# Making the squares and the fp16 high halves of q and k on ScalarE instead of GpSimd, in a fused attention and MoE block

## The chip, the cores and the metric

The kernel runs on one core of a Trainium2 chip. The metric is the device time in microseconds of one execution of the whole program; the time before is the median of three runs. TensorE, VectorE, ScalarE and GpSimd each work through their own list of instructions in order and meet only through semaphores; SyncE issues the DMAs. In the profile they are PE (with PEld for its weight loads), DVE, ACT, POOL and SP.

## The reference

The input is x of shape (8, 512, 128): eight batches of 512 tokens of 128 features. Cut to what matters:

```python
h = layernorm(x) * (1 + ca) + sa                  # ca, sa, ga, ... per batch, from silu(c) @ wmod
h = rmsnorm(h, norm_w)
q, k, v = split(h @ Wq), split(h @ Wk), split(h @ Wv)      # 16 heads of 64
q = q / max(norm(q), 1e-12) * (q_gamma + 1) * 8            # norm over the 64 of a head
k = k / max(norm(k), 1e-12) * (k_gamma + 1) * 8
sim  = tanh(q @ k.T / 50) * 50 / 8
attn = softmax(sim)                                        # 512 x 512 for each head
x = x + ga * (attn @ v) @ Wo
h = layernorm(x) * (1 + cb) + sb
x = x + gb * (routed_experts(h) + shared_experts(h))       # 16 experts, top 4, plus a shared pair
```

So every batch needs the sum of squares of every head's q and k at every token, and q and k scaled by its inverse root. The kernel then splits the normalised q and k into an fp16 high half and an fp16 remainder (the low half), so that fp16 matmuls keep nearly fp32 accuracy.

## The kernel before, in words

All work is cut into **slots**. A slot (b, h) is head h of batch b, and s = 16 b + h counts them; there are 128 heads, and a few slots before and after for what leads and what trails. Every engine has a function `slot(b, h)` that writes its instructions of a slot in a fixed order, and `run` calls it for the batches -1, 0 and 1, then in a hardware loop for 2 to 5, then for 6 and 7 and a short tail. No scheduler takes part: the order on each engine is the order in that function, and `wait_ge` on semaphores ties the engines together.

In slot (b, h) the stages work on different heads. Steps on q and k come in pieces: a piece a holds 128 tokens of the q and k of four heads (128 partitions x 512 values), and there is one piece for each slot.

- Piece s + 12: TensorE projects it into a PSUM bank (M6, named M in the profile), and ScalarE copies it to `qk` (L508).
- Piece s + 11: GpSimd squares it into the single buffer `sq` (L427), VectorE sums the squares of each head (L990), GpSimd multiplies the k half by gamma (L431). In the first batches (up to piece 26) ScalarE makes the squares instead, right after its copy and from PSUM (L513).
- In the slots with h = 0, 4, 8, 12, called norm slots here, VectorE turns 32 sums for each token into inverse roots by some ten small dependent steps (L916 to L924); it carries the last of them over into the next slot and copies the result to `hn` (L1115).
- Piece s + 7: GpSimd scales it by `hn` (L457), rounds it to fp16 into `qks` (L462, the high half) and subtracts that from the fp32 value (L466, the low half). `qks` has two buffers, taken in turn.
- Piece s + 5: TensorE transposes both halves, eight 128 x 128 transposes (L647), and ScalarE copies the result to `QK` (L499). The code waits for `qlo_rdy` of that piece, that is for the low half, which GpSimd made two slots before.
- Head s + 1: TensorE makes the scores (L613, L614), and ScalarE takes the tanh in two halves (L480).
- Head s: ScalarE takes the exponential (L489), GpSimd copies it to fp16 (`ph`, L438), VectorE makes the remainder (`pl` = `pr` - `ph`, L1019). Head s - 1: TensorE multiplies by v (L628 to L630), VectorE divides by the sums (L1030, L1032).
- Piece s + 8 of v: TensorE projects it into the same PSUM bank, ScalarE copies the high half (`Vh`, L530), VectorE makes the remainder (`Vl`, L1001).
- The experts of batch b - 1 run in the slots h = 6 to 14, one of nine tiles in each. TensorE makes gate and up in two halves (L590 to L592, `gate_up`), ScalarE takes their tanh (L572, `gate`), VectorE multiplies (L1047, L1053), then multiplies with the spread routing weights (L1015). The bank M7 is used by all of this in turn.

ScalarE's order in a slot is: gate tanh of the first half, L499, exponential of the second half of head s (L489), L508, gate tanh of the second half, first tanh of the scores (L480), `Vh` (L530), second tanh (L480), in odd slots a copy of the attention output (L555), first half of the next exponential (L489). GpSimd's is: L427, L431, L438, L457, L462, L466. On TensorE the transposes L647 stand near the start of the slot: in even slots ahead of the first half of `gate_up`, in odd slots behind it. VectorE's order is: first gate half, L990, root steps, second gate half, `Vl`, L1015, `pl`, division.

Of the kernel before, what the change touches and what calls it, by code (L numbers as in the profile page):

```python
# [29 lines left out]
ALU = mybir.AluOpType  # L30
# [6 lines left out]
NT = SEQ // P  # L37
# [16 lines left out]
LN_EPS = 1e-5  # L54
RMS_EPS = 1.1920928955078125e-07
NORM_MIN = 1e-12
SQUARES_ACT = HEADS + 11
RING = 2 * GH
UPPER = -4096
ROUTE_SCALE = 2.5  # L60
# [6 lines left out]
def block_kernel(nc, x, wqkv, wo, wg, wu, wd, wr, gq, gk, nw, ebias, cT, wmod, out):  # L67
    ctx = ExitStack()
    with ctx:
# [255 lines left out]
        hQ_rdy = sem("hQ_rdy")  # L325
        h2_split = sem("h2_split")
        sqa_d = sem("sqa_d")
        sq_d = sem("sq_d")
        kg_d = sem("kg_d")
        qn_d = sem("qn_d")  # L330
        qhi_d = sem("qhi_d")
# [12 lines left out]
        def live(b, h, ahead=0):  # L344

            return not isinstance(b, int) or 0 <= HEADS * b + h + ahead < LAST

        def act_squares(b):

            return isinstance(b, int) and b < 1  # L350

        def batch(b):
            return not isinstance(b, int) or 0 <= b < NB
# [33 lines left out]
        with nc.Block() as block:  # L387
# [24 lines left out]
            @block.gpsimd  # L412
            def _(pool):
                def slot(b, h):
                    i, s = h % GH, HEADS * b + h
                    if live(b, h, 11):

                        par, g, t = ((h + 11) // GH) % 2, (h + 11) % HEADS // GH, (h + 11) % NT
                        a = s + 11
                        hold(pool, qk_ev, a + 1)  # L420
                        if first(b, 0) and a == 0:
                            pool.wait_ge(gam_rdy, 1)
                        if act_squares(b):
                            pool.wait_ge(sqa_d, a + 1)
                        else:
                            hold(pool, ss_rdy, a)
                            nc.gpsimd.tensor_tensor(sq[:], qk[:, par, t].rearrange("p r n -> p (r n)"),  # L427
                                                    qk[:, par, t].rearrange("p r n -> p (r n)"),
                                                    ALU.mult).then_inc(sq_d, 1)
                            pool.wait_ge(sq_d, a + 1 - SQUARES_ACT)  # L430
                        nc.gpsimd.tensor_tensor(qk[:, par, t, 1], qk[:, par, t, 1], gam[:, GW * g:GW * g + GW],  # L431
                                                ALU.mult).then_inc(kg_d, 1)
                    if live(b, h):

                        hold(pool, exp_d, 2 * s + 2)
                        if not isinstance(b, int) or s >= 2:
                            hold(pool, o_ps, s - 1)
                        nc.gpsimd.tensor_scalar(ph[:, h % 2].rearrange("p a q -> p (a q)"),  # L438
                                                pr[:, h % 2].rearrange("p a q -> p (a q)"),
                                                1.0, 0.0, ALU.mult, ALU.add).then_inc(phi_d, 1)  # L440
                    if h == 3 and batch(b + 1):

                        if live(b, h, 12):
                            hold(pool, qk_ps, HEADS * b + h + 13)
                        pool.wait_ge(hQ_up, b + 2)
                        nc.gpsimd.tensor_tensor(hQ[1][:], aux[:], upQ, ALU.subtract).then_inc(hQ_rdy, 1)
                    if h == 5 and batch(b - 1):

                        pool.wait_ge(h2_up, b)
                        nc.gpsimd.tensor_tensor(h2[1][:], h2T[:], up2, ALU.subtract).then_inc(h2_split, 1)  # L450
                    if live(b, h, 7):

                        par, t, a = ((h + 7) // GH) % 2, (h + 7) % NT, s + 7
                        pool.wait_ge(hn_rdy, (GROUPS * b + (h + 7) // GH) + 1)
                        pool.wait_ge(kg_d, a + 1)
                        v = qk[:, par, t].rearrange("p r (h d) -> p (r h) d", d=DH)
                        nc.gpsimd.tensor_tensor(v, v, hn[:, t * 2 * GH:(t + 1) * 2 * GH].unsqueeze(2)  # L457
                                                .to_broadcast((P, 2 * GH, DH)), ALU.mult).then_inc(qn_d, 1)
                        hold(pool, qn_d, a + 1)
                        if live(b, h, 5):  # L460
                            hold(pool, t_ps, s + 5 + 1)
                        nc.gpsimd.tensor_scalar(qks[:, (h + 7) % 2, :, 0, :],  # L462
                                                qk[:, par, t].rearrange("p r (h d) -> p (r h) d", d=DH),
                                                1.0, 0.0, ALU.mult, ALU.add).then_inc(qhi_d, 1)
                        pool.wait_ge(qhi_d, a + 1)
                        nc.gpsimd.tensor_tensor(qks[:, (h + 7) % 2, :, 1, :],  # L466
                                                qk[:, par, t].rearrange("p r (h d) -> p (r h) d", d=DH),
                                                qks[:, (h + 7) % 2, :, 0, :], ALU.subtract).then_inc(qlo_rdy, 1)
                run(pool, slot)

            @block.scalar
            def _(act):
# [18 lines left out]
                def slot(b, h):  # L491
# [10 lines left out]
                    if live(b, h, 12):  # L502

                        par, a = ((h + 12) // GH) % 2, s + 12
                        act.wait_ge(qk_ps, a + 1)
                        if not isinstance(b, int) or a >= 8:
                            act.wait_ge(qlo_rdy, a - 8 + 1)
                        nc.scalar.activation(qk[:, par, i].rearrange("p r n -> p (r n)"), proj_banks(b)[0][:],  # L508
                                             ACT.Copy).then_inc(qk_ev, 1)
                        if isinstance(b, int) and a < SQUARES_ACT:  # L510
                            if a:
                                act.wait_ge(ss_rdy, a)
                            nc.scalar.activation(sq[:], proj_banks(b)[0][:], ACT.Square).then_inc(sqa_d, 1)  # L513
                    if h == 3 and batch(b + 1):

                        act.wait_ge(hQ_up, b + 2)
# [4 lines left out]
                    if tile:  # L521
                        gate(b, tile, 1)
                    tanh(b, h, 0)
                    if live(b, h, 8):

                        g, a = (h + 8) % HEADS // GH, s + 8
                        act.wait_ge(v_ps, a + 1)
                        if h == 8:
                            act.wait_ge(rV_rdy, b + 2)
                        nc.scalar.activation(Vh[:, i, GH * g:GH * g + GH, 0:DH],  # L530
                                             proj_banks(b)[1][:, 0:GW].rearrange("p (h d) -> p h d", d=DH), ACT.Copy,
                                             scale=rV[:, i:i + 1]).then_inc(v_ev, 1)
                    if tile == 0:
                        gate(b, tile, 1)
                    tanh(b, h, 1)
                    if h == 4 and batch(c):

                        act.wait_ge(x2_ps, b)
                        nc.scalar.activation(h2T[:], M7[:], ACT.Identity, scale=modC[:, 4:5],
                                             bias=modC[:, 3:4]).then_inc(h2_rdy, 1)  # L540
# [44 lines left out]
            def _(pe):  # L585
# [47 lines left out]
                def slot(b, h):  # L633
# [38 lines left out]
                    if live(b, h, 12):  # L672
# [4 lines left out]
                            pe.wait_ge(hQ_rdy, b + 2)  # L677
                        if first(b, 0):
                            if live(b, h, 11):
                                pe.wait_ge(sqa_d, s + 12)  # L680
                        elif live(b, h, 5):
                            pe.wait_ge(t_ev, s + 5 + 1)
                        elif live(b, h, 7):
                            pe.wait_ge(v_evac, s + 8)
                        elif live(b, h, 11):
                            pe.wait_ge(qk_ev, s + 12)
# [8 lines left out]
                    if live(b, h, 8):  # L695
# [4 lines left out]
                        if first(b, 0):  # L700
                            if live(b, h, 7):
                                pe.wait_ge(v_evac, s + 8)
                        elif live(b, h, 12):
                            pe.wait_ge(qk_ev, s + 13)
                            if isinstance(b, int) and s + 12 < SQUARES_ACT:
                                pe.wait_ge(sqa_d, s + 13)
                        elif live(b, h, 5):
                            pe.wait_ge(t_ev, s + 6)
                        mm3(proj_banks(b)[1][:, 0:GW], part(hV, slice(i * P, (i + 1) * P)),
# [174 lines left out]
            def _(dve):  # L884
# [71 lines left out]
                def slot(b, h):  # L956
# [26 lines left out]
                    if live(b, h, 11):  # L983

                        par, t = ((h + 11) // GH) % 2, (h + 11) % NT
                        if act_squares(b):
                            dve.wait_ge(sqa_d, s + 11 + 1)
                        else:
                            dve.wait_ge(sq_d, s + 11 + 1 - SQUARES_ACT)
                        V.tensor_reduce(ss[:, par, t, :], sq[:].rearrange("p (h d) -> p h d", d=DH),  # L990
                                        AX_X, ALU.add).then_inc(ss_rdy, 1)
                    between(b, h, 1)
# [325 lines left out]
```

## Time and profile before

| | us |
|---|---|
| median of 3 runs | 1417.48 |
| lowest, highest run | 1409.81, 1418.35 |
| span of the profiled execution | 1408.9 |
| DVE busy | 1156.9 (82%) |
| PE busy | 1053.4 (75%) |
| POOL busy | 990.1 (70%) |
| ACT busy | 859.5 (61%) |

No other time is known of the profiled execution than its span, which is within 1 us of the lowest run and 8.6 us below the median. No engine is busy throughout, so shares of busy time do not say what sets the end; slots have to be followed one by one. A slot is read off the list of instructions in order of time: it begins on ScalarE where L499 starts. The page gives 128 of these, and 8 batches of 16 slots fill nearly all of the span. The chain that ended last on the page reaches back only some microseconds, to the tail after the last head, and says nothing of the steady part.

### The profile page before, as it was taken

What the parts mean: (1) busy time and instruction counts of PE and PEld (TensorE: products, weight loads), DVE (VectorE), ACT (ScalarE), POOL (GpSimd) and SP (SyncE); (2) the same over time, 40 slices, a digit from 0 to 9 for tenths busy, and PEclk for the clock granted to TensorE, in tenths of its full rate; (3) what the DMA queues carried; (4) which work ended last, traced back from release to release, by engine and by line L of the source; (5) the groups of instructions that cost most, each with busy time, mean ns of one, the idle gap of its engine ahead of it and who ended that gap; (6) DMA issues with size and microseconds to landing.
All of it is one profiled execution on the core that took longest, in us unless ns stands there. A gap on an engine that the chain in (4) does not pass through costs nothing. (4 is left out here: it accounts for less than half of the span.)

```text
span 1408.9 us, 29317 instructions
## 1 busy us (share of the span) xinstructions
PE 1053.4 (75%) x10662; PEld 745.3 (53%) x10662; DVE 1156.9 (82%) x2125; ACT 859.5 (61%) x1172; POOL 990.1 (70%) x773
## 2 busy tenths in 40 slices
PE   3567778578786887778786778868877688777867
PEld 2444455466555664556554565546645466455544
DVE  5877789998789878998879987998879888688656
ACT  1477886556765766667656667657655576566621
POOL 2687888758986778778777688867778667775210
PEclk9989999889998999999998999989988899889988
DMA  4010001000010001000010000100010000000000
GB/s 166 5 34 16 16 17 31 16 1 17 16 39 16 17 12 30 16 16 17 17 40 16 2 16 19 39 16 17 3 30 16 16 16 17 19 13 16 16 16 7
DMA packets 19675, 30.43 MB, mean 22 GB/s; under 512 B 2112, under 2 KB 14400, under 8 KB 19392
## 3 DMA queue, kind: packets, MB, share of 16 engines
q1 hardware_dynamic: 19520, 28.40, 7.3%
q8 instruction: 92, 1.51, 0.5%
q14 instruction: 63, 0.52, 0.1%
HBM read 9.52 MB, written 2.10 MB: 8 GB/s over the span
## 5 line engine op out<-in xcount | busy, mean ns | idle before, releaser
L438 POOL TENSOR_SCALAR ph<-pr 128x2048 f16<-128x2048 f32 x128 | 248.2, 1939 | 260.1 <-ACT pr L489 259.8
L1019 DVE TENSOR_TENSOR pl<-pr,ph 128x2048 f16<-128x2048 f32 x128 | 316.7, 2474 | 4.2 <-POOL ph L438 4.2
L489 ACT ACTIVATE pr<-pr 128x1024 f32<-128x1024 f32 x256 | 270.4, 1057 | 0.0
L480 ACT ACTIVATE pr<-S 128x1024 f32<-128x1024 f32 x256 | 261.3, 1024 | 4.5 <-DVE pl L1019 4.5
L628 PE MATMUL O<-Vh,ph 128*128 128x65 f16 x2048 | 224.0, 203 | 3.3 <-DVE O_sb L1032 3.3
L629 PE MATMUL O<-Vl,ph 128*128 128x64 f16 x2048 | 223.0, 201 | 0.0
L630 PE MATMUL O<-Vh,pl 128*128 128x65 f16 x2048 | 222.7, 202 | 0.0
L466 POOL TENSOR_TENSOR qks<-qk,qks 128x512 f16<-128x512 f32 x128 | 210.2, 1642 | 10.7
L613 PE MATMUL S<-QK 128*128 128x512 f16 x512 | 206.9, 404 | 1.7 <-DMA KS<-QK 1.7
L614 PE MATMUL S<-QK,KS 128*128 128x512 f16 x512 | 204.3, 399 | 0.0
L628 PEld LDWEIGHTS O<-Vh,ph 128*128 128x128 f16 x2048 | 199.9, 103 | 7.8 <-DVE pl L1019 4.3
L629 PEld LDWEIGHTS O<-Vl,ph 128*128 128x128 f16 x2048 | 201.3, 104 | 4.8 <-issue 1.4
L499 ACT ACTIVATE QK<-M 128x1024 f16<-128x1024 f16 x128 | 130.9, 1023 | 118.1 <-PE M L647 115.7
L630 PEld LDWEIGHTS O<-Vh,pl 128*128 128x128 f16 x2048 | 200.7, 103 | 0.0
L457 POOL TENSOR_TENSOR qk<-qk,hn 128x512 f32<-128x512 f32 x128 | 140.1, 1095 | 13.8 <-DVE hn L1115 13.3
L462 POOL TENSOR_SCALAR qks<-qk 128x512 f16<-128x512 f32 x128 | 130.3, 1018 | 25.3 <-POOL qk L457 19.4
L427 POOL TENSOR_TENSOR sq<-qk 128x512 f32<-128x512 f32 x101 | 135.9, 1345 | 9.8 <-DVE ss L990 9.8
L572 ACT ACTIVATE xh<-M 128x256 f32<-128x256 f32 x126 | 48.4, 384 | 150.8 <-PE M L592 145.5
L647 PE MATMUL M<-ident,qks 128*128 128x128 f16 x1024 | 83.8, 228 | 65.8 <-DVE Vl L1001 52.4
L990 DVE TENSOR_REDUCE ss<-sq 128x8 f32<-128x512 f32 x128 | 87.0, 680 | 55.0 <-POOL sq L427 52.4
L431 POOL TENSOR_TENSOR qk<-qk,gam 128x256 f32<-128x256 f32 x128 | 110.3, 862 | 22.5 <-ACT sq L513 7.4
L647 PEld LDWEIGHTS M<-ident,qks 128*128 128x128 f16 x1024 | 67.5, 103 | 85.9 <-issue 56.4
(202 smaller groups left out, 2475.4 us busy)
## 6 DMA issues: line engine op xcount, KB each, us to landing
KS<-QK SPq DMA_DIRECT2D x64, 256.0 KB, 3.6
x_in<-in_x SPq DMA_DIRECT2D x8, 256.0 KB, 2.9
x<-in_x SPq DMA_DIRECT2D x8, 256.0 KB, 3.5
out<-hb SPq DMA_DIRECT2D x8, 256.0 KB, 2.6
pr<-in_wqkv SPq DMA_DIRECT2D x1, 1536.0 KB, 7.0
OT<-in_wg SPq DMA_DIRECT2D x1, 576.0 KB, 10.9
OT<-in_wu SPq DMA_DIRECT2D x1, 576.0 KB, 11.8
wd_sb<-in_wd SPq DMA_DIRECT2D x1, 576.0 KB, 12.8
```

The source lines that it names most:

```text
L438: nc.gpsimd.tensor_scalar(ph[:, h % 2].rearrange("p a q -> p (a q)"), pr[:, h % 2].rearrange("p a q -> p (a q)"), 1.0, 0.0, ALU.mult, ALU. ...
L457: nc.gpsimd.tensor_tensor(v, v, hn[:, t * 2 * GH:(t + 1) * 2 * GH].unsqueeze(2) .to_broadcast((P, 2 * GH, DH)), ALU.mult).then_inc(qn_d, 1)
L466: nc.gpsimd.tensor_tensor(qks[:, (h + 7) % 2, :, 1, :], qk[:, par, t].rearrange("p r (h d) -> p (r h) d", d=DH), qks[:, (h + 7) % 2, :, 0, ...
L480: nc.scalar.activation(pr[:, k, 2 * u:2 * u + 2, :], S[u][:], ACT.Tanh, scale=QSCALE * QSCALE / SOFTCLAMP).then_inc(tanh_d, 1)
L489: nc.scalar.activation(half, half, ACT.Exp, scale=SOFTCLAMP * DH ** -0.5).then_inc(exp_d, 1)
L613: mm(S[u][:, a, :], QK[:, 1, r, ks], QK[:, 0, r, :], start=True, stop=False)
L614: last = mm(S[u][:, a, :], KS[:, r, ks], QK[:, 0, r, :], start=False, stop=True)
L628: mm(o, ph[:, k % 2, t, qs], Vh[:, t, k, :], start=(t == 0), stop=False)
L629: mm(o[:, 0:DH], ph[:, k % 2, t, qs], Vl[:, t, k, :], start=False, stop=False)
L630: last = mm(o, pl[:, k % 2, t, qs], Vh[:, t, k, :], start=False, stop=(t == NT - 1))
L647: last = nc.tensor.transpose(T16[:, n, :], qks[:, (h + 5) % 2, n].rearrange("p a d -> p (a d)"), ident16[:])
L1019: V.tensor_tensor(pl[:, h % 2], pr[:, h % 2], ph[:, h % 2], ALU.subtract).then_inc(plo_rdy, 1)
```

## The change

ScalarE takes over two operations from GpSimd, with a new place in the order of each. The squares of piece s + 12 are made behind the first tanh, in every batch, and from `qk` in SBUF. The high half is now that of piece s + 6 and is made by ScalarE behind the second tanh, once GpSimd's scaling of that piece (done in the slot before) is there. GpSimd keeps the low half, now of piece s + 6, and waits for ScalarE's high half of the same slot. TensorE's transposes stay where they were, on piece s + 5.

```diff
@@ gpsimd, slot
                         a = s + 11
-                        hold(pool, qk_ev, a + 1)
...
-                        if act_squares(b):
-                            pool.wait_ge(sqa_d, a + 1)
-                        else:
-                            hold(pool, ss_rdy, a)
-                            nc.gpsimd.tensor_tensor(sq[:], qk[:, par, t].rearrange("p r n -> p (r n)"),
-                                                    qk[:, par, t].rearrange("p r n -> p (r n)"),
-                                                    ALU.mult).then_inc(sq_d, 1)
-                            pool.wait_ge(sq_d, a + 1 - SQUARES_ACT)
+                        hold(pool, sqa_d, a + 1)
                         nc.gpsimd.tensor_tensor(qk[:, par, t, 1], qk[:, par, t, 1], gam[:, GW * g:GW * g + GW],
                                                 ALU.mult).then_inc(kg_d, 1)
...
                                                 .to_broadcast((P, 2 * GH, DH)), ALU.mult).then_inc(qn_d, 1)
-                        hold(pool, qn_d, a + 1)
-                        if live(b, h, 5):
-                            hold(pool, t_ps, s + 5 + 1)
-                        nc.gpsimd.tensor_scalar(qks[:, (h + 7) % 2, :, 0, :],
+                    if live(b, h, 6):
+
+                        par, t, a = ((h + 6) // GH) % 2, (h + 6) % NT, s + 6
+                        pool.wait_ge(qhi_d, a + 1)
+                        nc.gpsimd.tensor_tensor(qks[:, (h + 6) % 2, :, 1, :],
                                                 qk[:, par, t].rearrange("p r (h d) -> p (r h) d", d=DH),
-                                                1.0, 0.0, ALU.mult, ALU.add).then_inc(qhi_d, 1)
-                        pool.wait_ge(qhi_d, a + 1)
-                        nc.gpsimd.tensor_tensor(qks[:, (h + 7) % 2, :, 1, :],
-                                                qk[:, par, t].rearrange("p r (h d) -> p (r h) d", d=DH),
-                                                qks[:, (h + 7) % 2, :, 0, :], ALU.subtract).then_inc(qlo_rdy, 1)
+                                                qks[:, (h + 6) % 2, :, 0, :], ALU.subtract).then_inc(qlo_rdy, 1)
@@ scalar, slot
                                              ACT.Copy).then_inc(qk_ev, 1)
-                        if isinstance(b, int) and a < SQUARES_ACT:
-                            if a:
-                                act.wait_ge(ss_rdy, a)
-                            nc.scalar.activation(sq[:], proj_banks(b)[0][:], ACT.Square).then_inc(sqa_d, 1)
...
                     tanh(b, h, 0)
+                    if live(b, h, 12):
+
+                        par, a = ((h + 12) // GH) % 2, s + 12
+                        act.wait_ge(qk_ev, a + 1)
+                        if not isinstance(b, int) or a:
+                            act.wait_ge(ss_rdy, a)
+                        nc.scalar.activation(sq[:], qk[:, par, i].rearrange("p r n -> p (r n)"),
+                                             ACT.Square).then_inc(sqa_d, 1)
...
                     tanh(b, h, 1)
+                    if live(b, h, 6):
+
+                        par, t, a = ((h + 6) // GH) % 2, (h + 6) % NT, s + 6
+                        act.wait_ge(qn_d, a + 1)
+                        if live(b, h, 4):
+                            act.wait_ge(t_ps, a - 1)
+                        nc.scalar.activation(qks[:, (h + 6) % 2, :, 0, :],
+                                             qk[:, par, t].rearrange("p r (h d) -> p (r h) d", d=DH),
+                                             ACT.Copy).then_inc(qhi_d, 1)
@@ tensor and vector: waits only
-                                pe.wait_ge(sqa_d, s + 12)
+                                pe.wait_ge(qk_ev, s + 12)
...
-                            if isinstance(b, int) and s + 12 < SQUARES_ACT:
-                                pe.wait_ge(sqa_d, s + 13)
...
-                        if act_squares(b):
-                            dve.wait_ge(sqa_d, s + 11 + 1)
-                        else:
-                            dve.wait_ge(sq_d, s + 11 + 1 - SQUARES_ACT)
+                        dve.wait_ge(sqa_d, s + 11 + 1)
```

ScalarE's list in an odd slot with experts, from the copy of the transposes on. Before:

```order
L499 ACTIVATE QK<-M 128x2x4x128 [waits t_ps]
L489 ACTIVATE pr<-pr 128x1024 [waits tanh_d]
L508 ACTIVATE qk<-M 128x512 [waits qlo_rdy,qk_ps]
L572 ACTIVATE xh<-M 128x256 [waits gu_rd,gu_ps]
L480 ACTIVATE pr<-S 128x1024 [waits plo_rdy,s_ps]
L530 ACTIVATE Vh<-M,rV 128x4x64 [waits v_ps]
L480 ACTIVATE pr<-S 128x1024 [waits s_ps]
L555 ACTIVATE OT<-M 128x512 [waits ot_ps]
L489 ACTIVATE pr<-pr 128x1024 [waits tanh_d]
```

The same stretch of the changed kernel:

```order
L482 ACTIVATE QK<-M 128x2x4x128 [waits t_ps]
L472 ACTIVATE pr<-pr 128x1024 [waits tanh_d]
L491 ACTIVATE qk<-M 128x512 [waits qlo_rdy,qk_ps]
L568 ACTIVATE xh<-M 128x256 [waits gu_rd,gu_ps]
L463 ACTIVATE pr<-S 128x1024 [waits plo_rdy,s_ps]
L509 ACTIVATE sq<-qk 128x512 [waits ss_rdy,qk_ev]
L517 ACTIVATE Vh<-M,rV 128x4x64 [waits v_ps]
L463 ACTIVATE pr<-S 128x1024 [waits s_ps]
L529 ACTIVATE qks<-qk 128x8x64 [waits t_ps,qn_d]
L551 ACTIVATE OT<-M 128x512 [waits ot_ps]
L472 ACTIVATE pr<-pr 128x1024 [waits tanh_d]
```

The squares stand ahead of `Vh`, and the high half (`qks`) stands between the second tanh and the copy of `OT`.

GpSimd's list of one slot of the hardware loop, before:

```order
L427 TENSOR_TENSOR sq<-qk 128x512 [waits qk_ev,ss_rdy]
L430 REGISTER_ALU
L431 TENSOR_TENSOR qk<-qk,gam 128x256 [waits sq_d]
L361 ISA
L438 TENSOR_SCALAR ph<-pr 128x2048 [waits exp_d,o_ps]
L457 TENSOR_TENSOR qk<-qk,hn 128x512 [waits kg_d,hn_rdy]
L462 TENSOR_SCALAR qks<-qk 128x8x64 [waits qn_d,t_ps]
L466 TENSOR_TENSOR qks<-qk,qks 128x8x64 [waits qhi_d]
```

And in the changed kernel:

```order
L417 TENSOR_TENSOR qk<-qk,gam 128x256 [waits sqa_d]
L355 ISA
L424 TENSOR_SCALAR ph<-pr 128x2048 [waits exp_d,o_ps]
L443 TENSOR_TENSOR qk<-qk,hn 128x512 [waits kg_d,hn_rdy]
L449 TENSOR_TENSOR qks<-qk,qks 128x8x64 [waits qhi_d]
```

Two of six operations are gone, and the last one waits on a semaphore that is now ScalarE's.

## Rows read from the trace of the kernel before

**Rows 1.** Groups of instructions: line, engine, shapes, count | busy us, mean ns | idle before.
```profile
L466 POOL TENSOR_TENSOR qks<-qk,qks 128x512 f16<-128x512 f32 x128 | 210.2, 1642 | 10.7
L427 POOL TENSOR_TENSOR sq<-qk 128x512 f32<-128x512 f32 x101 | 135.9, 1345 | 9.8 <-DVE ss L990 9.8
...
L517 ACT ACTIVATE hQ<-hj 128x512 fp32r<-128x512 f32 x8 | 5.0, 627 | 20.0 <-DVE hj L1154 20.0
```

**Rows 2.** Timeline of ScalarE, slot h = 10, batch 3: start us, us, instruction, idle before.
```profile
649.13 1.02 ACT L499 ACTIVATE QK<-M 128x1024 f16<-128x1024 f16 x1
...
653.23 0.48 ACT L530 ACTIVATE Vh<-M,rV 128x256 f16<-128x256 f32 x1
653.60 1.02 ACT L480 ACTIVATE pr<-S 128x1024 f32<-128x1024 f32 x1
654.50 1.06 ACT L489 ACTIVATE pr<-pr 128x1024 f32<-128x1024 f32 x1
...
656.48 1.02 ACT L499 ACTIVATE QK<-M 128x1024 f16<-128x1024 f16 x1
```

**Rows 3.** Timeline of VectorE in the same slot.
```profile
653.74 0.48 DVE L1001 SCALAR_TENSOR_TENSOR Vl<-M,rV,Vh 128x256 f16<-128x256 f32 x1 [0.45 <-ACT Vh L530]
...
654.73 2.70 DVE L1019 TENSOR_TENSOR pl<-pr,ph 128x2048 f16<-128x2048 f32 x1
```

**Rows 4.** Timeline of GpSimd: low half beside `pl` (slot 10), and alone (slot 12).
```profile
655.38 3.08 POOL L466 TENSOR_TENSOR qks<-qk,qks 128x512 f16<-128x512 f32 x1
...
672.70 1.19 POOL L466 TENSOR_TENSOR qks<-qk,qks 128x512 f16<-128x512 f32 x1
```

**Rows 5.** Timeline of TensorE at the start of slot h = 10.
```profile
647.00 0.61 PE L647 MATMUL M<-ident,qks 128*128 128x128 f16 x8
647.85 0.38 PE L590 MATMUL M<-h,wg_sb 128*128 128x256 f32 x1 [0.24 <-ACT OT L555]
```

**Rows 6.** Timeline of ScalarE: starts of slots h = 1, 2, 3, 4, 7, 8, 12, 13 and the next 0.
```profile
553.79 1.02 ACT L499 ACTIVATE QK<-M 128x1024 f16<-128x1024 f16 x1 [5.88 <-PE M L647]
...
562.14 1.02 ACT L499 ACTIVATE QK<-M 128x1024 f16<-128x1024 f16 x1 [1.48 <-PE M L647]
...
570.72 1.02 ACT L499 ACTIVATE QK<-M 128x1024 f16<-128x1024 f16 x1 [1.14 <-PE M L647]
...
580.25 1.02 ACT L499 ACTIVATE QK<-M 128x1024 f16<-128x1024 f16 x1 [2.66 <-PE M L647]
...
617.88 1.02 ACT L499 ACTIVATE QK<-M 128x1024 f16<-128x1024 f16 x1 [0.49 <-PE M L647]
...
628.59 1.02 ACT L499 ACTIVATE QK<-M 128x1024 f16<-128x1024 f16 x1
...
665.46 1.02 ACT L499 ACTIVATE QK<-M 128x1024 f16<-128x1024 f16 x1
...
679.41 1.02 ACT L499 ACTIVATE QK<-M 128x1024 f16<-128x1024 f16 x1
...
704.37 1.02 ACT L499 ACTIVATE QK<-M 128x1024 f16<-128x1024 f16 x1 [2.49 <-PE M L647]
```

**Rows 7.** Timeline of VectorE: `pl` in the slots h = 2, 3 and 7.
```profile
569.45 3.04 DVE L1019 TENSOR_TENSOR pl<-pr,ph 128x2048 f16<-128x2048 f32 x1
...
579.15 2.28 DVE L1019 TENSOR_TENSOR pl<-pr,ph 128x2048 f16<-128x2048 f32 x1
...
624.94 2.40 DVE L1019 TENSOR_TENSOR pl<-pr,ph 128x2048 f16<-128x2048 f32 x1
```

**Rows 8.** Timeline of VectorE: sums of squares in h = 0, 4, 12; a root step in 12.
```profile
543.98 0.69 DVE L990 TENSOR_REDUCE ss<-sq 128x8 f32<-128x512 f32 x1 [2.86 <-POOL sq L427]
...
589.38 0.67 DVE L990 TENSOR_REDUCE ss<-sq 128x8 f32<-128x512 f32 x1
...
668.03 0.69 DVE L990 TENSOR_REDUCE ss<-sq 128x8 f32<-128x512 f32 x1 [1.42 <-POOL sq L427]
...
668.98 1.76 DVE L916 TENSOR_SCALAR nt_<-nx 128x32 int32<-128x32 int32 x1
```

More of the change, by code:

```diff
@@ L56 @@
 NORM_MIN = 1e-12
-SQUARES_ACT = HEADS + 11
 RING = 2 * GH
@@ L327, in block_kernel @@
         sqa_d = sem("sqa_d")
-        sq_d = sem("sq_d")
         kg_d = sem("kg_d")
@@ L346, in live @@
             return not isinstance(b, int) or 0 <= HEADS * b + h + ahead < LAST
-        def act_squares(b):
-            return isinstance(b, int) and b < 1
         def batch(b):
```

## The prediction, made before the changed kernel was run

> **What bounds the kernel now.** The page's busy shares come first, and they name no bound: VectorE, the busiest engine, idles for a sixth of the span. The costliest groups come next [rows 1]. They show GpSimd's low half at 1642 ns on the mean and its squares at 1345 ns, and these means must hold waits inside, because the same low half takes 1.19 us in one place and 3.08 us in another [rows 4]. So I read one slot on every engine in order of time, slot h = 10 of batch 3 [rows 2, 3, 4]. ScalarE's slot runs from 649.13 to 656.48, 7.35 us, with hardly a gap in the second part. VectorE waits 0.45 us for `Vh`, makes `Vl`, multiplies the expert tile (L1015), and starts `pl` at 654.73. GpSimd's low half starts at 655.38, inside `pl`, and ends at 658.46. `pl` ends at 657.43, so the low half ends 1.03 us after it: it stood still until `pl` was through and then ran as it runs alone. That costs nothing today, since TensorE needs this low half only two slots on.
>
> At the pair VectorE and GpSimd, the rows thus show a lock that is held for a whole instruction and not a shared rate. The Trainium skill ("SBUF — State Buffer", section "Who interferes with whom") says the same of a VectorE instruction with two SBUF inputs and a GpSimd instruction that reads SBUF: whichever issues first has the shared read interface, and the other blocks fully. By a proportional share instead, the low half would end by twice its 1.19 us, some 0.5 us earlier than by the lock, and each slot below would be shorter by that; the trace agrees with the lock.
>
> **What the change removes.** GpSimd loses the squares and the high half, about 1.0 and 0.6 us a slot. VectorE's sums no longer wait for squares of the same slot: 2.86 us in slot 0, 1.42 us in slot 12 [rows 8]. In slot 12 a root step, L916, took 1.76 us although it handles 32 values, because GpSimd's `ph` had just begun; 1.4 us earlier it gets in ahead of `ph`. I take slot 0 shorter by 2.5 (bounds 0 and 2.9) and slot 12 by 2.3 (1.4 to 3.0). Slots 4, 5, 6 and 8 gain from fewer GpSimd instructions between the root and routing steps, but in slot 4 ScalarE's squares must now wait for L990, which stands 9.13 us behind the slot's start (580.25 to 589.38) [rows 6, 8], and everything behind them on ScalarE waits too. I take 1 us of gain for the four together, with bounds from 4 of gain to 2 of loss. Relief in all: 5.8 us a batch.
>
> **What it adds.** Two ScalarE operations of 512 values a slot. The trace has no such square from SBUF, so I take the copy of the same shape from SBUF, 627 ns [rows 1]. Consecutive ScalarE instructions overlap by 0.1 (`Vh` runs 0.48, the next starts 0.37 later) [rows 2], so each moves what is behind it by 0.53.
>
> **What it moves.** This decides. TensorE's transposes in slot s + 1 need the low half of piece s + 6, which is now made in slot s, behind ScalarE's high half, which is behind the second tanh. Slack of two slots has become none, and a closed ring comes up: transposes, L499, exponential, `qk`, first tanh, squares, `Vh`, second tanh, high half, low half, transposes of the next slot. With `Vh` at t on ScalarE, from slot 10 [rows 2, 3]:
> - The low half is ready at t + 0.37 + 0.90 + 0.63 + 0.05 for the handover = t + 1.95.
> - `pl` starts at t + 1.50 (653.23 to 654.73), 0.45 us before. So `pl` gets in first and the low half stands behind it.
> - `pl` alone is 2.28 [rows 7], and the low half ends 1.03 later.
>
> The slot then lasts 4.10 (649.13 to `Vh` at 653.23) + 0.53 + 1.50 + 2.28 + 1.03 = 9.44 us to the end of the low half, and 0.7 more for the transposes (0.61 [rows 5]) and two handovers: **10.15 us**. Where the next slot is even and has a tile, TensorE does the transposes, then `gate_up`, and ScalarE the gate tanh, all ahead of L499: 649.13 - 647.00 less the 0.24 waited [rows 2, 5] is 1.9 in place of 0.65, so **11.4 us**. In a slot without a tile L1015 is missing and `pl` starts about 0.55 earlier: **9.6 us**.
>
> Slots that are set by this ring:
> - h = 7, 11, 13 at 11.4, h = 10, 14 at 10.15, h = 15, 1, 2, 3 at 9.6: 92.9 us.
> - VectorE starts `pl` late in three of them anyway [rows 6, 7]. Slot 2: 7.31 behind the start where the ring gives 5.6, so +1.7. Slot 7: 7.06 + 0.53 for 6.13, +1.5. Slot 3: 8.43 for 5.6, +2.8 if `pl` is first and +1 if the low half is, since both are ready at nearly one time; +1.9 taken.
> - Together 98.0 us. Before they took 26.46 (h = 1 to 3) + 10.71 (h = 7) + 7.35 + 8.98 (h = 10, 11) + 24.96 (h = 13 to 15) = 78.5 [rows 2, 6]. Loss 19.5.
> - Slot 9 lies on the edge between the two orders: 0 or 2.1, +1 taken.
>
> The loss is 20.5 us a batch, the net 20.5 - 5.8 = **14.7 us**. Batches 1 to 6 carry it in full. Batch 0 has no tiles and batch 7 runs out of pieces, and I count each as a half: 7 x 14.7 = 103 us. On the profiled execution that is 1408.9 + 103 = 1512. The median of the runs is 8.6 us above that execution, so the prediction for a median is 1417.5 + 103 = **1520 us**, 7% slower.
>
> Edits at no cost: TensorE's waits for the squares before the first batches become waits for the copy, which comes no later; the hundred microseconds of start-up change by a few either way.
>
> **The rivals.**
> 1. *The low half goes before `pl`.* If `pl` is late by 0.5 us in most slots, GpSimd takes the lock first, and the ring gets shorter by 9.44 - (4.10 + 0.53 + 1.95 + 1.19) = 1.65 us. Nine slots give back 15, slots 9 and 2 some 2 more, and of the loss 3.5 is left, with the relief a net gain of 2 a batch: 1404 us. Against it: `pl` follows `Vh` by 1.50 on a list that doesn't change, and a VectorE that now has idle time in each slot won't be late.
> 2. *The other side, faster.* The long slots 0, 4, 6, 8 and 12 are VectorE's, and the whole use of the change is there: fewer GpSimd instructions for the small steps to stand behind. If the relief is at its upper bounds (2.9 + 3.0 + 4 = 10 us a batch), and the low half is also first, the net gain is 6 to 7 us a batch: 1417 - 45 = 1372. It decides from the point at which `pl` starts later than `Vh` + 1.95. The Trainium skill speaks for this side ("Perfetto Trace Analysis", section "Optimizing GPSIMD Operations"): it advises to prefer other engines to GpSimd where that can be done. By that rule alone the change should gain; the trace agrees that GpSimd stands in VectorE's way [rows 8], but says nothing for the ring.
> 3. *TensorE slows as well.* It now idles 2 to 3 us in each slot ahead of the transposes. The page's row of granted clocks stands at 8 or 9 tenths already, so stretches at the lower of the two levels exist. If the waits add such a stretch in half of the ten ring slots, at about 1.5 us each, 7 x 7.5 = 52 us come on top: 1572. With slots 3 and 9 at their dear ends and little relief, 1600.
>
> **How the numbers follow.** The ring with `pl` first has a chance of 0.65, since each link is a row and the order hangs on 0.45 us; its own range, from the bounds of the relief and of slots 3 and 9, is 1475 to 1555. Rival 1 has 0.12, rival 2 has 0.08, rival 3 has 0.15. The range that should hold the time 8 times in 10 is 1450 to 1590: it takes in the ring, half-way cases towards rival 1, and most of rival 3. What a measurement of this kernel can tell from no change is about 1%, 14 us. Slower by more: 0.65 + 0.15 = 0.80. Rival 1 lies at the edge of it and goes half to each: within 1% 0.06, faster 0.08 + 0.06 = 0.14.
>
> **What would show it.** In the profile after, the waits: TensorE's transposes behind GpSimd's low half should be the largest wait, hundreds of microseconds. `pl` and the low half: in plain slots the low half should start within `pl` and end 1.03 us after it, its mean going well above 1642 ns. Slot 10 should be near 10.2 us, slot 11 near 11.4, slot 0 and 12 two microseconds shorter. VectorE's wait for the squares should be gone and its busy time should fall, because its steps stand less behind GpSimd. I am wrong if the low half is seen to run first and alone at 1.2 us in most slots, or if slots 10, 11, 13 and 14 keep their lengths.

## The result: 1536.6 us, 8.5% slower

The changed kernel takes 1536.6 us (median of 4 runs, 1529.4 to 1538.5) where the kernel before takes 1415.3 beside it; the ratio is 1.0854, with a 95% interval of 1.0818 to 1.0891. The profiled execution has a span of 1536.8 us, 127.9 more than before.

The page of the kernel after: busy time of the engines, and the groups that answer to [rows 1], with what they waited for (busy us, mean ns | idle before, releaser).

```profile
PE 1116.3 (73%) x10662; PEld 775.5 (50%) x10662; DVE 1065.7 (69%) x2125; ACT 973.1 (63%) x1401; POOL 784.0 (51%) x544
...
L449 POOL TENSOR_TENSOR qks<-qk,qks 128x512 f16<-128x512 f32 x128 | 282.7, 2209 | 267.2 <-ACT qks L529 267.2
...
L643 PE MATMUL M<-ident,qks 128*128 128x128 f16 x1024 | 96.5, 249 | 264.1 <-POOL qks L449 258.4
```

GpSimd lost 206 us of work and VectorE 91, ScalarE gained 114, and no engine is busy for more than 73% of the span. TensorE waits 258 us ahead of its transposes (L643, L647 before) for GpSimd's low half (L449, L466 before). The low half went from 1642 ns on the mean to 2209 although GpSimd has less to do.

Two groups of ScalarE, from the view of lines, give the price of the added work.

```profile
L529 ACT ACTIVATE qks<-qk 128x512 f16<-128x512 f32 x128 | 82.4, 644 | 0.0
L509 ACT ACTIVATE sq<-qk 128x512 f32<-128x512 f32 x128 | 80.8, 631 | 23.4 <-DVE ss L981 23.1
```

The same slot as in [rows 2 to 4] (h = 10, batch 3) in order of time, from four engines' timelines: start us, us, instruction, idle before.

```profile
717.96 1.02 ACT L482 ACTIVATE QK<-M 128x1024 f16<-128x1024 f16 x1
...
722.00 0.63 ACT L509 ACTIVATE sq<-qk 128x512 f32<-128x512 f32 x1
722.52 0.48 ACT L517 ACTIVATE Vh<-M,rV 128x256 f16<-128x256 f32 x1
722.88 1.03 ACT L463 ACTIVATE pr<-S 128x1024 f32<-128x1024 f32 x1
723.78 0.65 ACT L529 ACTIVATE qks<-qk 128x512 f16<-128x512 f32 x1
...
728.46 1.02 ACT L482 ACTIVATE QK<-M 128x1024 f16<-128x1024 f16 x1 [2.81 <-PE M L643]
```
```profile
724.03 2.29 DVE L1010 TENSOR_TENSOR pl<-pr,ph 128x2048 f16<-128x2048 f32 x1
```
```profile
724.51 2.82 POOL L449 TENSOR_TENSOR qks<-qk,qks 128x512 f16<-128x512 f32 x1 [1.38 <-ACT qks L529]
```
```profile
727.38 1.03 PE L643 MATMUL M<-ident,qks 128*128 128x128 f16 x8 [2.24 <-POOL qks L449]
728.21 0.63 PE L609 MATMUL S<-QK 128*128 128x512 f16 x1
```

`Vh` stands 4.56 us behind the slot's start, `pl` 6.07, the low half 6.55. `pl` is ahead by 0.48 us and ends at 726.32; the low half ends at 727.33, 1.01 later; the transposes follow 0.05 later; L482 of the next slot, idle for 2.81 us, follows them. The slot lasts 10.50 us where it took 7.35.

Batch 3 slot by slot, each from one L499 (L482 after) to the next, in us; the forecast is the length before plus what the prediction gives each slot:

| slots h | before | forecast | after |
|---|---|---|---|
| 0 | 13.1 | 10.6 | 10.5 |
| 1, 2, 3 | 26.5 | 32.4 | 32.1 |
| 4, 5, 6, 8 | 48.1 | 47.1 | 39.5 |
| 7 | 10.7 | 12.9 | 17.5 |
| 9 | 10.1 | 11.1 | 10.1 |
| 10, 11 | 16.3 | 21.6 | 23.1 |
| 12 | 14.0 | 11.7 | 11.2 |
| 13, 14, 15 | 25.0 | 31.2 | 34.2 |
| the batch | 163.7 | 178.4 | 178.1 |

And by stretches of the whole run: start-up 80.9 us before and 88.3 after (+7.3), batch 0 129.5 and 157.3 (+27.8), batches 1 to 6 993.0 and 1086.6 (+93.7, 15.6 a batch), the rest 205.5 and 204.6 (-0.9).

### The profile page after: what moved, and what is told of

The parts are those of the page before. It is cut to its first block and busy times, and to the rows that moved or that the text cites. A ratio compares the mean times of both kernels' runs of the same rounds, so it can differ in the third digit from the quotient of the medians.

```text
span 1536.8 us, 29127 instructions
## 1 busy us (share of the span) xinstructions
PE 1116.3 (73%) x10662; PEld 775.5 (50%) x10662; DVE 1065.7 (69%) x2125; ACT 973.1 (63%) x1401; POOL 784.0 (51%) x544
## 3 DMA queue, kind: packets, MB, share of 16 engines
q8 instruction: 92, 1.51, 0.4%
## 5 line engine op out<-in xcount | busy, mean ns | idle before, releaser
L449 POOL TENSOR_TENSOR qks<-qk,qks 128x512 f16<-128x512 f32 x128 | 282.7, 2209 | 267.2 <-ACT qks L529 267.2
L1010 DVE TENSOR_TENSOR pl<-pr,ph 128x2048 f16<-128x2048 f32 x128 | 296.3, 2315 | 1.8 <-POOL ph L424 1.2
L643 PE MATMUL M<-ident,qks 128*128 128x128 f16 x1024 | 96.5, 249 | 264.1 <-POOL qks L449 258.4
L482 ACT ACTIVATE QK<-M 128x1024 f16<-128x1024 f16 x128 | 130.8, 1022 | 168.1 <-PE M L643 167.0
L609 PE MATMUL S<-QK 128*128 128x512 f16 x512 | 230.8, 451 | 0.0
L610 PE MATMUL S<-QK,KS 128*128 128x512 f16 x512 | 226.7, 443 | 0.0
L643 PEld LDWEIGHTS M<-ident,qks 128*128 128x128 f16 x1024 | 71.0, 111 | 300.3 <-POOL qks L449 247.7
L624 PE MATMUL O<-Vh,ph 128*128 128x65 f16 x2048 | 213.3, 199 | 3.3 <-DVE O_sb L1023 3.3
L625 PE MATMUL O<-Vl,ph 128*128 128x64 f16 x2048 | 212.8, 197 | 0.0
L992 DVE SCALAR_TENSOR_TENSOR Vl<-M,rV,Vh 128x256 f16<-128x256 f32 x120 | 57.8, 481 | 212.0 <-ACT Vh L517 211.8
L1038 DVE SCALAR_TENSOR_TENSOR xh<-xh,M 128x256 f32<-128x256 f32 x126 | 52.6, 418 | 152.4 <-ACT xh L568 152.0
L491 ACT ACTIVATE qk<-M 128x512 f32<-128x512 f32 x116 | 69.3, 598 | 112.8 <-PE M L588 111.4
L417 POOL TENSOR_TENSOR qk<-qk,gam 128x256 f32<-128x256 f32 x128 | 104.6, 817 | 12.7 <-DVE gam L969 7.1
```

Of the source, the lines that this page charges most:

```text
L449: nc.gpsimd.tensor_tensor(qks[:, (h + 6) % 2, :, 1, :], qk[:, par, t].rearrange("p r (h d) -> p (r h) d", d=DH), qks[:, (h + 6) % 2, :, 0, ...
L609: mm(S[u][:, a, :], QK[:, 1, r, ks], QK[:, 0, r, :], start=True, stop=False)
L610: last = mm(S[u][:, a, :], KS[:, r, ks], QK[:, 0, r, :], start=False, stop=True)
L624: mm(o, ph[:, k % 2, t, qs], Vh[:, t, k, :], start=(t == 0), stop=False)
L625: mm(o[:, 0:DH], ph[:, k % 2, t, qs], Vl[:, t, k, :], start=False, stop=False)
L643: last = nc.tensor.transpose(T16[:, n, :], qks[:, (h + 5) % 2, n].rearrange("p a d -> p (a d)"), ident16[:])
```

## The experiments

Two theories stood against each other. **The ring**: transposes, ScalarE up to the high half, low half and again transposes follow each other without slack in every slot, with the low half behind `pl`. **The load**: ScalarE has 1.05 us more to do in each slot, ahead of `Vh` and of the exponential. Each ratio is to the kernel before, run beside it on the same chip (medians 1415.5 and 1411.6 us on the two chips used).

### The high half two slots ahead

```diff
 # ScalarE, behind the second tanh; GpSimd's low half likewise
-                    if live(b, h, 6):
-                        par, t, a = ((h + 6) // GH) % 2, (h + 6) % NT, s + 6
+                    if live(b, h, 7):
+                        par, t, a = ((h + 7) // GH) % 2, (h + 7) % NT, s + 7
                         act.wait_ge(qn_d, a + 1)
-                        if live(b, h, 4):
+                        if live(b, h, 5):
                             act.wait_ge(t_ps, a - 1)
-                        nc.scalar.activation(qks[:, (h + 6) % 2, :, 0, :],
+                        nc.scalar.activation(qks[:, (h + 7) % 2, :, 0, :],
```

> The changed kernel, with the high half on ScalarE and the low half on GpSimd made for piece s + 7 instead of s + 6. Engines, operations and their places in each list stay; only TensorE's transposes get the low half one slot sooner. The ring theory: the transposes no longer wait, so the loss goes and the relief stays: 1385 us, between 1360 and 1420, though the low half is still held up behind pl (mean above 2 us). The rival that ScalarE's two more operations a slot (1.05 us of its time) are the cost: nothing changes for it, about 1530 us.

Measured: 1355.4 us, ratio 0.958 (0.955 to 0.961). Both operations are on ScalarE, in the same places and at the same price (631 and 640 ns), and the kernel is 181 us faster than the changed one and 4% faster than the one before. The load by itself is refuted as the cause. The view of the low half's line in this kernel (duration min/median/max in ns; who waited for it, us and times):

```profile
L449 POOL TENSOR_TENSOR qks<-qk,qks x128: 1152/2420/3150, 47.0 to 1238.2; 128x512 f16<-128x512 f32 x128
...
  PEld M L643: 4.5, 4
  PE M L643: 3.4, 4
```

The low half is held up behind `pl` as before, with a median of 2420 ns, and hardly anyone waits for it. The lock costs only where the ring is closed. The gain is larger than expected: 1385 us was expected, and the measured time lies 5 us below the range. Batches 1 to 6 take 7.6 us each less than in the kernel before, where the prediction gave the relief 5.8, and batch 0 and what comes after batch 6 take another 15 us less. Slot 0 of batch 3 takes 10.9 us (13.1 before), slot 10 takes 7.7 (7.35 before).

### The low half ahead of `pl`

```diff
                         dve.wait_ge(phi_d, s + 1)
+                        if live(b, h, 6):
+                            dve.wait_ge(qlo_rdy, s + 7)
                         V.tensor_tensor(pl[:, h % 2], pr[:, h % 2], ph[:, h % 2], ALU.subtract).then_inc(plo_rdy, 1)
```

> The changed kernel with one more wait: VectorE starts pl only when GpSimd's low half of the same slot is done. The ring theory with the lock: the low half runs alone at 1.2 us, about 1.4 us earlier in each slot in which it stood behind pl, and pl is late where nobody needs it at once: about 85 such slots by 1.2 to 1.5 us, so 1425 us, between 1400 and 1460. If the ring is closed by the wait alone and the lock has no part, a further wait can only cost: 1536 or more. If ScalarE's load is the cost: 1536 or more.

Measured: 1461.4 us, ratio 1.033 (1.030 to 1.036). An added wait makes the changed kernel 75 us faster. Neither a ring closed by the wait alone nor ScalarE's load allows that; the lock does. But 75 is two thirds of the expected 111 and 1 us outside the range. Slot h = 10 on GpSimd and VectorE:

```profile
686.24 1.17 POOL L449 TENSOR_TENSOR qks<-qk,qks 128x512 f16<-128x512 f32 x1 [2.02 <-ACT qks L529]
687.36 0.73 POOL L417 TENSOR_TENSOR qk<-qk,gam 128x256 f32<-128x256 f32 x1
```
```profile
687.51 2.73 DVE L1012 TENSOR_TENSOR pl<-pr,ph 128x2048 f16<-128x2048 f32 x1 [1.67 <-POOL qks L449]
```

The low half runs alone at 1.17 us, and the slot takes 9.06 us instead of 10.50. But GpSimd goes on at once with the next multiplication by gamma (L417), 0.15 us ahead of `pl`, and now `pl` stands behind that: 2.73 us, and 2612 ns on the mean of all 128 (2315 in the changed kernel). ScalarE's squares also wait 55 us in all for VectorE's sums, which come behind `pl` in VectorE's order, where they waited 23. Who starts first blocks the other, in this direction too. The Trainium skill puts it as "Issue order, not op shape, decides who blocks" ("SBUF — State Buffer", section "Who interferes with whom"); by that rule the added wait only turns the order round, and the trace agrees on both sides, 2.82 for 1.17 us on GpSimd and 2.73 for 2.29 on VectorE.

### High half first, squares last

```diff
 # ScalarE
                     tanh(b, h, 0)
-                    squares of piece s + 12
+                    high half of piece s + 6
 ...
                     tanh(b, h, 1)
-                    high half of piece s + 6
+                    squares of piece s + 12
```

> The changed kernel with the squares and the high half exchanged on ScalarE: high half behind the first tanh, squares behind the second. The same work on each engine. The ring theory: the high half ends at about 4.7 us of the slot, the low half starts behind GpSimd's scaling at 5.2 and is done at 6.4, ahead of or just beside pl, and the transposes no longer wait long: 1385 us, between 1350 and 1430. The rival that ScalarE's load is the cost: 1530 us.

Measured: 1372.7 us, ratio 0.967 (0.963 to 0.972). The same work and the same distance of one slot to the transposes, and 164 us less (1385 us was expected). The ring is still there but shorter, since the high half ends at 4.7 us of slot 10 and the low half runs from 5.1 to 6.3, ahead of `pl` at 6.1. Its mean falls to 1460 ns. TensorE still waits 73 us for it, in 34 slots and not in 105:

```profile
PE M L643 <- POOL qks L449: 72.8, 34, 5.0
```

### Squares alone

```diff
 # GpSimd and ScalarE: high and low half as in the kernel before,
 # both on GpSimd for piece s + 7; squares as in the changed kernel
-                    if live(b, h, 6):
-                        ... pool.wait_ge(qhi_d, a + 1); low half of piece s + 6
+                        hold(pool, qn_d, a + 1)
+                        ... high half of piece s + 7
+                        pool.wait_ge(qhi_d, a + 1)
+                        ... low half of piece s + 7
```

> Half of the change: the squares on ScalarE as in the changed kernel, high and low half on GpSimd for piece s + 7 as before. The ring theory: no ring, and some relief of VectorE from GpSimd's squares, against 0.53 us more ahead of Vh on ScalarE: 1390 us, between 1365 and 1420. If the squares' place ahead of Vh is what costs (0.53 us in each of 128 slots, and the wait for the sums): 1470 us or more.

Measured: 1364.5 us, ratio 0.963 (0.961 to 0.966). This half of the change is worth 51 us, more than I gave the whole relief (7 x 5.8 = 41 us) and a little beyond the expected range. ScalarE's squares wait 95 us for VectorE's sums, and that does no harm that outweighs it.

### The halves alone

```diff
 # GpSimd's squares, their waits and act_squares() stay as in the kernel before
+                    high half of piece s + 6 on ScalarE, behind the second tanh
+                    low half of piece s + 6 on GpSimd
```

> The other half of the change alone: high half on ScalarE and low half a slot later, as in the changed kernel; the squares stay on GpSimd. The ring theory: the ring is there with pl ahead of the low half, 0.53 us shorter for the missing squares ahead of Vh; GpSimd's squares find room in its idle time. About 1490 us, between 1465 and 1520. If the squares on ScalarE are a needed part of the loss: 1450 us or less.

Measured: 1508.9 us, ratio 1.068 (1.065 to 1.070). All the loss is in this half: 97 us alone. On top of it the squares cost 28 us more (25 by the two ratios), though they gain 51 by themselves. They now stand in the ring ahead of `Vh`: slot 10 of batch 3 has `Vh` at 4.09 us and lasts 10.02 without them, and has it at 4.56 and lasts 10.50 with them. So this edit has two effects of opposite signs, and which one shows depends on whether the ring is closed.

### Squares behind the high half

The next three start from the first experiment (high half two slots ahead).

```diff
                     tanh(b, h, 0)
-                    squares of piece s + 12
                     Vh
                     tanh(b, h, 1)
                     high half of piece s + 7
+                    squares of piece s + 12
```

> The kernel with both operations on ScalarE and the high half two slots ahead (1355 us), with the squares behind the high half instead of ahead of Vh. With the ring gone, what is left of the cost is 0.5 us ahead of Vh in the slots where VectorE waits for Vh, and the wait of the squares for the sums (80 us) ahead of Vh in the slots h = 3, 4 and 6: 1335 us, between 1315 and 1355. If VectorE's own work sets the slots: 1355 us.

Measured: 1341.3 us, ratio 0.949 (0.947 to 0.951), the fastest kernel of the study. With the ring open the move is worth 14 us (13 by the two ratios, which were taken on two chips). `Vh` comes 0.5 us earlier, and the squares' wait for the sums falls from 80 to 17 us.

### Sums at the end of VectorE's slot

```diff
 # VectorE: the reduction moves from behind hidden(b, tile, 0) to ahead of between(b, h, 7)
-                    if live(b, h, 11):
-                        dve.wait_ge(sqa_d, s + 11 + 1)
+                    if live(b, h, 12):
+                        dve.wait_ge(sqa_d, s + 12 + 1)
```

> The kernel with both operations on ScalarE and the high half two slots ahead (1355 us), with VectorE's sums of squares taken at the end of its slot for piece s + 12 instead of at the start of the next. ScalarE's squares then rarely wait for the sums. If that wait (80 us in all, in three slots of each batch) is on the path: 1335 us, between 1320 and 1350. If these slots are set by VectorE's root and routing steps whatever Vh does: 1355 us.

Measured: 1356.0 us, ratio 0.959 (0.955 to 0.962), against 0.958 without it. The squares' wait for the sums is halved (80 to 39 us) and the time stays, as the second of the two expected cases has it. Either that wait was not on the path, or the sums' new place cost as much as it saved: slot 4 of batch 3 takes 15.0 us, where it took 13.4 without this edit. That the gain of the experiment before is the earlier `Vh` rather than the shorter wait is therefore likely but not shown.

### Both

The two edits above at once.

> Both of these at once: squares behind the high half, sums at the end of VectorE's slot. VectorE may then have to wait for squares that come late in the slot (they end about 6.5 us after its start, VectorE's slot ends at 8 to 10), which should be rare. If both gains are real and apart: 1320 us, between 1300 and 1350.

Measured: 1349.5 us, ratio 0.958 (0.954 to 0.963), with runs from 1342 to 1361 us. 1320 us was expected if both gains were real and apart, and they are not: the kernel is 8 us slower than with the squares last alone, measured beside it. Why, and why its runs spread more, is open.

## Why the prediction was right, point by point

**The ring**: right, link by link, in the slot it was worked out for. Forecast for slot 10: `Vh` at 4.10 + 0.53 = 4.63 (measured 4.56), `pl` 1.50 later (1.51), low half ready 1.95 behind `Vh` (1.99), its end 1.03 behind `pl` (1.01), slot 10.15 us (10.50). TensorE's wait for the low half is the largest of that engine, 258 us, as said. The experiments show it as a cause and not only as a picture: opened by one slot of lead, 181 us go; shortened, 164; with the low half first, 75. (Rival 1's saving in the ring is 9.44 - 7.77 = 1.67 us, not 1.65, which changes nothing.)

**The lock's part**: right in kind. Rival 1, the low half first in most slots, did not come about by itself: in 90 of 128 cases the low half starts within `pl`. Slot 9 was called the edge case, and batch 3 shows the cheap side of it: the low half started 0.09 us ahead of `pl` and held it up, and the slot kept its 10.1 us.

```profile
714.79 3.21 DVE L1010 TENSOR_TENSOR pl<-pr,ph 128x2048 f16<-128x2048 f32 x1
```
```profile
714.70 1.16 POOL L449 TENSOR_TENSOR qks<-qk,qks 128x512 f16<-128x512 f32 x1 [0.82 <-ACT qks L529]
```

Batch 3 is the exception. In the other five of batches 1 to 6 `pl` came first in slot 9, and it took 11.4 to 12.4 us. I had taken 1 us of loss; the mean of the six batches is 1.9.

**The price of the added operations**: 627 ns taken from the copy of the same shape, 631 and 644 measured.

**The relief and the loss**: both were sized too low, and the two errors nearly cancel. The change of the slots' lengths in us:

| slots h | forecast | batch 3 | mean of batches 1 to 6 |
|---|---|---|---|
| 0 | -2.5 | -2.7 | -4.6 |
| 12 | -2.3 | -2.7 | -2.6 |
| 4, 5, 6, 8 | -1.0 | -8.6 | -6.5 |
| 7 | +2.2 | +6.8 | +5.4 |
| 9 | +1.0 | 0.0 | +1.9 |
| 1, 2, 3 | +5.9 | +5.6 | +5.5 |
| 10, 11 | +5.2 | +6.7 | +6.6 |
| 13, 14, 15 | +6.2 | +9.2 | +10.1 |
| the batch | +14.7 | +14.4 | +15.6 |

The relief (first three rows) was forecast at 5.8 us a batch and measured at 13.7; the loss was forecast at 20.5 and measured at 29.3. That the net comes out within 1 us is in part luck. Slot 12 has the right size, but the reason given for it, a root step that gets in ahead of `ph`, holds only in part: that step (L916 before, L910 after) does get in at 0.18 us, but two steps later another one stands behind `ph`, which begins at 743.27.

```profile
743.31 1.89 DVE L914 SCALAR_TENSOR_TENSOR nt_<-ny 128x32 f32<-128x32 f32 x1
```

The gain of 8.6 us in slots 4, 5, 6 and 8 is not all relief, since slots 6 and 7 have to be read as one: VectorE's routing steps that stretched slot 6 now stretch slot 7, where TensorE waits for them in the midst of the slot.

```profile
686.25 0.61 PE L663 MATMUL ACC<-ident,cs 128*32 128x128 f16 x4 [4.90 <-DVE cs L1268]
```

Slots 4 to 8 together took 58.8 us before, 60.0 by the forecast, 57.0 after. What was missed there in batch 3 is above all slot 4, 14.9 to 9.5 us. I had reckoned with ScalarE's squares waiting for L990, which stood 9.13 us behind the slot's start [rows 8]. In the changed kernel the sums stand 2.2 us behind it:

```profile
653.10 0.68 DVE L981 TENSOR_REDUCE ss<-sq 128x8 f32<-128x512 f32 x1
```

VectorE comes to slot 4 without a backlog, because the lengthened plain slots before it gave it time to work it off. So the length of a slot that one engine sets depends on how far this engine is behind when it begins, and a gain there is in part paid for by the loss in its neighbours. That the backlog counts for more than the relief is borne out by two of the experiments. With the squares alone, slot 4 of batch 3 takes 14.8 us. With both operations on ScalarE and the ring open it takes 13.4. So of the 5.4 us that slot 4 lost, 1.5 come with the relief and 3.9 only with the closed ring. The gain also depends on the low half's place: in batches 3 to 5, where it ran alone in slot 4, the slot took 9.5 us, and in batches 1, 2 and 6, where it stood behind `pl`, 11.0 to 11.4.

**Slots 11, 13 and 15**: 12.55, 12.44 and 11.43 us for 11.4, 11.4 and 9.6. Part of this is rival 3, which came true in a few slots of the ring. Slot 11 begins with TensorE's rows above: the transposes took 1.03 us instead of 0.61 and the scores 0.63 instead of 0.38, after TensorE had waited 2.24 us. A little later in the same slot, TensorE and the wait on ScalarE:

```profile
730.73 0.80 PE L586 MATMUL M<-wqkv_sb,hQ 128*128 128x512 f32 x1
731.37 0.40 PE L587 MATMUL M<-wqkv_sb,hQ 128*128 128x512 f32 x1
```
```profile
732.04 0.60 ACT L491 ACTIVATE qk<-M 128x512 f32<-128x512 f32 x1 [1.62 <-PE M L588]
```

The view of windows (us from the start: length, busy of each engine, granted clock, DMA) has slots 14 and 15 beside each other:

```profile
764.70:775.00 10.30, 6.77 (x80) 4.99 (x79) 7.23 (x15) 7.10 (x11) 6.41 (x4) 1.00 0.21 53
775.00:786.40 11.40, 8.33 (x77) 5.37 (x76) 3.97 (x11) 7.22 (x10) 5.82 (x4) 0.80 0.02 5
```

The granted clock is 1.00 in slot 14, all of it at the upper level of 2.4 GHz, and 0.80 in slot 15, a part of it at 1.2 GHz. What this costs can be read from slot 11, which has the same instructions in each of the batches 1 to 6, with the low half behind `pl` each time. The same view for slot 11 of batches 1, 3 and 5:

```profile
367.77:379.14 11.37, 8.46 (x92) 6.29 (x91) 4.91 (x8) 8.00 (x12) 6.41 (x4) 1.00 0.01 1
728.46:741.01 12.55, 9.68 (x92) 6.68 (x91) 4.64 (x7) 7.99 (x12) 6.41 (x4) 0.91 0.01 1
1095.69:1109.77 14.08, 11.20 (x91) 7.99 (x90) 4.85 (x8) 8.00 (x12) 6.41 (x4) 0.75 0.01 1
```

At a granted clock of 1.00 the slot lasts 11.37 us, as forecast (11.4), and `Vh` starts 4.81 us behind the slot's start. In batch 3 `Vh` starts at 5.99, the slot is 1.2 us longer, and the ring hands that on. Slot 13 shows the same, 11.39 us at 1.00 in batch 5 and 12.4 at 0.87 to 0.90 in the others, where in batch 3 the slow matmuls stand at the slot's end. No experiment held the clock apart from the ring, so this share is read from slots at either level and not tested. Slots 11, 13 and 15 lie 3.4 us a batch above their forecast over the six batches, which is an estimate of the share; rival 3 had put 7.5 on it. For slot 15, 1.7 of the 3.4, no slot at 1.00 shows what it takes without.

**Batch 0**: a miss. I counted it as half a batch, 7 us; it lost 28. Nine of its slots took 6.2 to 7.7 us, so the ring at 9.3 to 10.5 costs them the most, and only the two longest (11.0 and 12.6 us) give 1.1 and 2.7 back. The start-up lost 7 us, counted as nothing. Against this, batch 7 and the tail, counted with 7 us, lost nothing.

In sum 14.7 us were forecast for a full batch and 15.6 measured, and 103 us in all against 128 in the profiled execution and 121 between the medians. Of the 25 us that are missing in the profiled execution, batch 0 has 20, the start-up 7 and the six full batches 6, and batch 7 with the tail takes 8 off. The mechanism was right; the term that put the sum low is the half batch for batch 0.

## What to carry to other kernels

Before work is moved to an emptier engine, count the distance, in slots, between the new producer and the consumer, and write down the ring that closes when it reaches one: its length is the slot, however idle every engine is (no engine of the changed kernel was busy for more than 73% of the span). Here one slot of lead more turned 8.5% of loss into 4% of gain with the same instructions in the same places. And when the ring is open, put work that is needed late behind work that others wait for: the squares moved from ahead of `Vh` to behind the high half made the best kernel, 1341 us.

## What the runs showed of the hardware that was not expected

The block between VectorE and GpSimd runs in both directions, from one instruction to the next. Putting one instruction behind another freed GpSimd (1.17 us for 2.82) and let the next GpSimd instruction, which started 0.15 us ahead, catch `pl` (2.73 us for 2.29). And a wait of 2.24 us on TensorE was followed by matmuls at the lower clock (scores at 0.63 for 0.38 us) through the first part of slot 11, which made a ring already too long longer by 1.2 us, while a wait of 2.56 us ahead of slot 12 left them at 0.38. The length of the wait alone does not tell which of the two follows.
